# Another order of ScalarE's copies within a turn of a graph-attention kernel

### What does this kernel compute?

```python
xl = (x @ Wl).reshape(N, H, O)
xr = (x @ Wr).reshape(N, H, O)
s = jax.nn.leaky_relu(xl[src] + xr[dst], NEG_SLOPE)
e = jnp.einsum('eho,ho->eh', s, a)
m = jax.ops.segment_max(e, dst, num_segments=N)
ex = jnp.exp(e - m[dst])
denom = jax.ops.segment_sum(ex, dst, num_segments=N)
alpha = ex / (denom[dst] + 1e-16)
out = jax.ops.segment_sum(xl[src] * alpha[:, :, None], dst, num_segments=N)
```

### What was edited?

It touches ScalarE's order in an attention turn alone. The copy of the pick masks and the spread of the flags for the next turn come before the softmax weights (`w_turn`); the copy of the marks comes behind them. At the end of the turn the second share's rows are copied before the second share of the one-hot is widened. The instructions themselves and VectorE's order stay as they were.

```diff
                 if not last:
                     act.wait_ge(s_added, turn_all + 1)
                     copy(xr_carry[:, :].unsqueeze(2), xr[:, :, G - 1:G]).then_inc(s_xr_carried, 1)
-                    act.wait_ge(s_xr_carried, l * (TURNS - 1) + turn + 1)
-                    act.sem_inc(s_passed, 1)
-                    turn_marks((use + k + 1) * 16, 1 - k)
                     turn_masks(turn + 1, 1 - k)
+                    spread_same(turn_all + 1, turn + 1)
                 else:
...
                 else:
-                    spread_same(turn_all + 1, turn + 1)
+                    act.wait_ge(s_xr_carried, l * (TURNS - 1) + turn + 1)
+                    act.sem_inc(s_passed, 1)
+                    turn_marks((use + k + 1) * 16, 1 - k)
                     rows_copied(turn_all + 2, use + k, 0, 1 - k)
...
                 if not last:
+                    rows_copied(turn_all + 2, use + k, 1, 1 - k)
                     if widened:
                         widen_turn(l, i, k, 1, fresh)
-                    rows_copied(turn_all + 2, use + k, 1, 1 - k)
```

### What did one profiled run look like?

The page is one execution under the profiler, slowest core; times in us unless marked ns, Lnnn a source line. Parts: engine busy times, 40 slices in busy tenths (PEclk is TensorE's granted clock), DMA queues, the critical chain, the costliest instruction groups (busy, mean ns, idle before and its releaser), DMA issues.

```text
span 7035.8 us, 92697 instructions
## 1 busy us (share of the span) xinstructions
PE 5553.2 (79%) x22976; PEld 4500.0 (64%) x22976; DVE 5037.3 (72%) x7373; ACT 4615.5 (66%) x6093; POOL 4853.9 (69%) x5111
## 2 busy tenths in 40 slices
PE   0588888888838888888865888888882999999995
PEld 0466666666626777777744777777771777777773
DVE  6588888888847888888864888888885344343442
ACT  0377777777726888888853888888881555555553
POOL 2666666666667777777767777777774777777774
PEclk9988898888858999999977999999996999999996
DMA  8344445455424555555543555555552444444441
GB/s 347 108 147 147 147 147 147 147 150 150 149 78 139 155 166 155 166 155 166 156 125 94 155 166 155 165 156 165 156 164 53 136 133 136 130 133 135 130 132 45
DMA packets 419825, 1018.62 MB, mean 145 GB/s; under 512 B 162514, under 2 KB 195268, under 8 KB 415446
## 3 DMA queue, kind: packets, MB, share of 16 engines
q1 hardware_dynamic: 194242, 560.85, 23.6%
q0 software_dynamic: 164208, 181.25, 14.2%
q10 hardware_dynamic: 61348, 276.27, 9.6%
HBM read 633.43 MB, written 384.49 MB: 145 GB/s over the span
## 4 chain that ended last, share of the span: by engine, by line
issue 34%; DVE 29%; ACT 23%; POOL 5%; PE 3%; DVEq 2%; ACTq 2%; DMA 2%; SPq 0%; POOLq 0%
DVE sb_s_run L1056 11%; ACT sb_v_in L620 9%; ACT sb_turn_out L620 7%; DVE pG L1022 6%; DVE pG L1025 4%; DVE sb_wide L1009 3%; ACT sb_hot L620 3%; POOL sb_hot_f L441 3%; PE pG L529 2%; POOL marks L445 2%; ACT pB L700 2%; DVE sb_s L1221 2%; ACT sb_pick_turn L620 1%; DVE sb_XR L963 1%; DVE pG L1028 1%
## 5 line engine op out<-in xcount | busy, mean ns | idle before, releaser
L529 PE MATMUL pG<-sb_xl_parts,sb_hot 128*128 128x476 f32 x21952 | 5217.9, 397 | 1064.1 <-ACT sb_hot L620 830.3
L441 POOL DMA_INDIRECT sb_xl<-xl_table,sb_idx x4704 | 4459.3, 948 | 1751.3 <-issue 1484.5
L529 PEld LDWEIGHTS pG<-sb_xl_parts,sb_hot 128*128 128x128 f32 x21952 | 4301.6, 199 | 2020.6 <-issue 1387.3
L620 ACT ACTIVATE sb_hot<-sb_wide 128x1792 fp32r<-128x1792 bf16 x784 | 1320.0, 1697 | 583.4 <-DVE sb_wide L1009 287.4
L1022 DVE COPY_PREDICATED pG<-sb_pick_turn,pG 128x408 f32<-128x408 int32 x784 | 453.0, 578 | 1071.8 <-ACT sb_pick_turn L620 1021.8
L1056 DVE TENSOR_TENSOR_SCAN sb_s_run<-pB,sb_v_in 128x544 f32<-128x544 f32 (+1 forms) x784 | 1009.2, 1329 | 27.9 <-ACT sb_turn_out L620 22.8
L620 ACT ACTIVATE sb_turn_out<-sb_s_run 128x1088 f32<-128x1088 f32 (+1 forms) x392 | 826.7, 2109 | 8.8 <-DVE sb_s_run L1056 8.8
L620 ACT ACTIVATE sb_xl<-pG 128x136 f32<-128x136 f32 (+2 forms) x826 | 236.9, 289 | 703.5 <-DVE pG L1028 620.2
L1049 DVE TENSOR_TENSOR_SCAN pB<-sb_same_c,pB 128x1024 f32<-128x1024 f32 x294 | 674.8, 2295 | 10.1
L620 ACT ACTIVATE sb_v_in<-sb_v_g 128x1024 f32<-128x1024 f32 x291 | 600.8, 2065 | 0.0
L620 ACT ACTIVATE pB<-sb_mark 128x960 f32<-128x960 f32 x294 | 561.3, 1909 | 55.3 <-ACT sb_xr_carry L620 53.4
(11 more groups left out here) (201 smaller groups left out, 2593.3 us busy)
## 6 DMA issues: line engine op xcount, KB each, us to landing
sb_wide<-hots SPq DMA_DIRECT2D x294, 896.0 KB
state_rows<-sb_turn_out ACTq DMA_DIRECT2D x294, 576.0 KB
sb_mark<-marks SPq DMA_DIRECT2D x294, 512.0 KB, 4.3
hots<-sb_wide SPq DMA_DIRECT2D x98, 896.0 KB, 4.0
sb_xl<-xl_table,sb_idx POOLq DMA_INDIRECT x4704
marks<-sb_hot_f ACTq DMA_DIRECT2D x32, 1568.0 KB
agg_rows<-sb_turn_out ACTq DMA_DIRECT2D x98, 512.0 KB
sb_wide<-codes SPq DMA_DIRECT2D x98, 128.0 KB, 6.4
```

What stands on the lines that cost most here:

```text
L441: return pool.indirect_dma_start(out=dst, out_offset=None, in_=table, in_offset=bass.IndirectOffsetOnAxis(ap=index, axis=0))
L529: product = pe.matmul(pG[:, a, 0:GB * TW], hot[k][:, m, a * P:(a + 1) * P], xl_part[part][:, m * GB * TW:(m + 1) * GB * TW], start=(m == 0 ...
L620: return act.activation(out, in_, ACT.Copy)
```

### How long did it take before?

| what | value |
|---|---|
| median of 3 runs (range) | 7037.84 us (7034.35 to 7038.1) |
| profiled execution, its own time | 7037.6 us |
| its span in the trace | 7035.8 us |
| mean granted TensorE clock | 0.909 |
| busy PE | 5553.2 us (79%) |
| busy VectorE (DVE) | 5037.3 us (72%) |
| busy GpSimd (POOL) | 4853.9 us (69%) |
| busy ScalarE (ACT) | 4615.5 us (66%) |
| DMA, mean over the span | 145 GB/s |

### Faster or slower?

New time over old: 0.9821, so faster.

| | before | after |
|---|---|---|
| median of 4 runs (range) | 7037.47 us (7034.35 to 7038.1) | 6910.72 us (6910.59 to 6911.16) |
| ratio, 95% interval | | 0.9821 [0.9804, 0.9838] |
| profiled execution, its own time | 7037.6 us | 6911.16 us |
| its span in the trace | 7035.8 us | 6909.3 us |

The account below looks back on a forecast made before the run. VectorE was taken to set the attention turns, with GpSimd's gathers the next floor in layers 1 and 2. Gains of 52 and 72 us sum to 124 us: 7037.8 - 124 = 6914 us, range 6885 to 6960 us.

Parts of the forecast that it names:

- That the wait sits on the path that sets the turn: Attention layers: VectorE sets the turn's length; its 0.76 us idle before the first selection (0.73 in layer 0) goes.
- That layers 1 and 2 keep only a part: Layers 1 and 2: twelve gathers make a 15.0 us floor, so only about 0.27 us a turn returns, 52 us.
- That layer 0 keeps the whole wait: Layer 0: turn longer, GpSimd waits 2.77 us for VectorE, so the whole wait is gained, 97 x 0.74 = 72 us.
- That the later marks have room: ScalarE's marks, about 1.8 us later, end near 3024.6; VectorE wants them at about 3025.2, 0.6 us slack.
- the way by which the kernel would have got slower: Later marks hold up the scan of XR, 0.2 us lost in each of 291 turns, about 7096 us; slower 0.06.
- That the second share's rows are harmless: Attention turn: the second share's rows come earlier, which was claimed harmless; no size given.

### Why was the prediction right, and which of its sizes were off?

The main cause of the 126.8 us is VectorE's wait for the pick masks. Once a turn (the work on 16 edges of each partition) VectorE stood 0.7 us in front of its first selection (the copy that picks, under the masks, among the rows that TensorE gathered), because ScalarE copied the masks only behind a 1.9 us copy of the marks. With only the mask copy moved ahead, and nothing else of the change, the kernel took 6913.7 us against 7038.4 before, where the whole change took 6910.7.

*That the wait sits on the path that sets the turn.* Right. It was VectorE's order with this wait, not GpSimd's gathers, that set the turn in the attention layers of the kernel before: giving GpSimd one gather less to do there did not shorten it (7047.0 us in one execution, against 7038.4), and taking the wait away did. So an engine that was busy 72% of the whole time (1294 of 1479 us, 87%, in layer 1) paid for this wait. In layer 1 the idle time in front of the selection fell from 70.9 to 4.2 us in 97 turns.

*That layers 1 and 2 keep only a part.* Right, and this is the step that made the number. The prediction compared GpSimd's twelve gathers of a turn, at 1.25 us each about 15.0 us, with a turn of 15.29 us, and allowed 0.27 us a turn there instead of the whole 0.76; its own two numbers differ by 0.29, and it gives no reason for the 0.27. Measured: 15.26 to 14.95 us, 0.31 us a turn. The mean of the 97 turns lies a little under 15.0 us: 20 gathers of layer 1, not twelve, had started when its first sum did, so 1156 and not 1164 fell into these turns. The rest came back, most of it as a new wait, for gathered rows in front of the sum: 0.5 us before, 46.8 us after, in layer 1. Taking one gather a turn out of the changed kernel let layers 1 and 2 fall by another 29 us each, to 14.66 us a turn (one execution), and layer 0 not at all.

*That layer 0 keeps the whole wait.* Right in kind: a turn there is longer, because VectorE also builds the one-hot matrices for TensorE's products (17.38 us against 15.26 before the change), and GpSimd still waits 1.89 us for VectorE after the change. The size was a little off: 0.67 us a turn, not 0.74, since 0.04 us stay in front of the selection and the prediction took its wait from single turns, above layer 0's mean of 0.72. Layer 0 gave 64.9 us for the predicted 72, layers 1 and 2 gave 60.4 for the predicted 52. The two misses offset each other, so the total (6914 predicted, 6910.7 measured) looks closer than its terms were.

*That the later marks have room.* Right: the copy of the marks now stands behind the softmax weights, and in the turn read after the change it ends at 3016.48 us, while the instruction that needs the marks starts at 3017.00, as soon as VectorE's weighted rows are done. The margin is half a microsecond, about the 0.6 us reckoned, and that instruction waits 0.0 us in the 97 turns of layer 1. So the way by which the kernel would have got slower did not open.

*That the second share's rows are harmless.* Right: copying the rows picked from the second half of TensorE's products earlier, with nothing else changed, measures 1.0005 [0.9996, 1.0015] of the time before, so it costs nothing clear of noise and gains nothing either. It took away the 10.9 us for which VectorE waited in front of its sum in 86 turns of layer 0, and the wait for ScalarE's factors one instruction later grew from 6.6 to 24.9 us.

On how the limit is read: in layer 1 after the change GpSimd is busy 1092 of 1449 us (75%) and VectorE 1303 (90%), yet GpSimd sets the turn. Each gather is 0.94 us busy, and none of the 641 gathers between 2400 and 3200 us starts with a pause in front of it under 0.30 us, so 75% is all that this engine reached with these gathers. The Trainium skill, page "Perfetto Trace Analysis", section "Identifying the Most-Contended Engine", says that for GpSimd the occupancy is a fair measure of how close the engine is to its limit; by that rule VectorE would be the one to optimise here. This trace does not agree (75% at the limit), and the run of the changed kernel with eleven gathers a turn decides it: layer 1 fell from 1450.5 to 1421.6 us.

### What carries over to other kernels?

When the engine that sets the pace waits for a tiny copy, look at what stands ahead of that copy in its own engine's queue: here a 0.2 us copy behind a 1.9 us one cost 0.7 us in each of 291 turns, and moving one line gave nearly the whole gain. Before counting such a wait as gained, work out the next limit from a stretch in which that engine runs freely (its pause after each instruction included), and do it for each stage by itself, because one edit met two different limits in this kernel. A wait in front of an instruction with two conditions is worth only what the second condition leaves.

### What did the runs show of the hardware?

A pause that the trace calls "issue" can hide a wait. In the kernel before, GpSimd's gathers in part of layer 1 had 206.1 us of pauses for 628 gathers, all called "issue", or 0.328 us each; after the change it is 195.4 us for 641, or 0.305. Before the change the pauses are of two kinds. 575 of the 628 are 0.30 or 0.31 us; the other 53 stand in front of the first gather of a turn's set of twelve, where the program waits for VectorE to be done with the buffer (and for the indices), and are in turn 0.38 to 0.49 and 0.69 to 0.75 us. One of these (start us, us):

```profile
3011.61 0.94 POOL L441 DMA_INDIRECT sb_xl<-xl_table,sb_idx  x1 [0.72 <-issue]
```

After the change all 641 are 0.30 to 0.32 us, those that the trace puts down to VectorE too: nothing holds the gathers up any more. These are GpSimd's groups between 2400 and 3200 us, before:

```profile
L441 POOL DMA_INDIRECT sb_xl<-xl_table,sb_idx x628 | 594.9, 947 | 206.1 <-issue 206.1
```

After:

```profile
L441 POOL DMA_INDIRECT sb_xl<-xl_table,sb_idx x641 | 606.0, 945 | 195.4 <-issue 191.4 <-DVE sb_v_g L1105 4.0
```

The difference is about 0.28 us for each set of twelve, close to the 0.31 us by which the turn got shorter. GpSimd looked as if it ran without a break before the change, but had just that much room.

A gather's row on GpSimd ends well before the instruction that needs its data can start. In the chain of waits after the change, in layer 2, the piece from the start of a set's last gather to the sum that waited for it is 4.78 us, while the gather itself is 0.95 us on the engine (start us, us, what):

```profile
4171.22 4.78 DMA sb_xl<-xl_table,sb_idx
4176.12 1.23 DVE sb_s L1079
```

The Trainium skill, page "Perfetto Trace Analysis", section "DMA Instruction — SWDGE (GPSIMD)", says that the profiler's end of such an instruction is the end of writing its descriptors, not of moving the data; this trace agrees that the end of the row is not the end of the move (0.95 us against 4.78). What ends the row no run here shows.
